# Early-fusion transformer block: the next image's conv and projection products go to a half bank of their own, ScalarE copies them out, and the set-up is reordered

## What was changed

The pieces' products leave `ROWS`. They go to `JOB`, the upper 256 columns of the bank `MISC`, whose lower half serves the small transposes; two semaphores of their own, `job_ready` and `job_free`, order them. ACT copies each product out one step later, in place of DVE. The two halves of the values are one product. The conv is issued in three parts of 4 taps at three different places; each part after the first starts with a matmul that puts the partial sum (`pt`, through the identity `idf`) back into the bank, and ACT copies `pt` out after each part. Every kind of work has its own head and step in the plans. PE waits on `job_free` ahead of a transpose in `MISC` where a product was issued shortly before. In the set-up, three memsets of the key stack go from DVE to POOL, those of the values come after the first bias, the first conv of `build` starts once the taps are copied, and the product of the sub-key biases comes between the first and the second conv.

```diff
...
+CONVS = ("conv0", "conv1", "conv2")
+TAPS_AT = -(-len(TAPS) // len(CONVS))
+SHARED_BANK = CONVS + ("rows", "cols", "keys", "values")
+PIECE = {"conv0": (2, 2), "conv1": (3, 2), "conv2": (3, 6), "rows": (4, 2), "norm": (4, 3), "cols": (5, 2), "keys": (5, 6),
+         "split": (5, 9), "values": (6, 6)}
+TEXT = {"norm": (1, 2), "cols": (2, 0), "keys": (2, 2), "split": (2, 9), "values": (2, 6)}
 NONE = {}
...
-ONE = {0: (("conv", "a"),), 1: (("rows", "a"),), 3: (("cols", "a"),), 4: (("keys", "a"),),
-       7: (("values", "a", 0), ("values", "a", 1))}
-LAST = {0: (("conv", "a"),), 1: (("rows", "a"), ("conv", "b")), 2: (("cols", "a"), ("rows", "b")), 3: (("keys", "a"),),
-        4: (("values", "a", 0), ("values", "a", 1), ("cols", "b")), 5: (("keys", "b"),),
-        6: (("values", "b", 0), ("values", "b", 1))}
...
+ONE = {"a": PIECE}
+FIRST = {"t": TEXT, "a": dict(PIECE, conv0=(2, 8))}
...
+LAST = {"a": {"conv0": (2, 0), "conv1": (2, 2), "conv2": (2, 6), "rows": (2, 8), "norm": (2, 9), "cols": (3, 6), "keys": (3, 8),
+              "split": (3, 10), "values": (4, 0)},
+        "b": {"conv0": (3, 2), "conv1": (4, 2), "conv2": (4, 6), "rows": (4, 8), "norm": (4, 9), "cols": (5, 6), "keys": (5, 8),
+              "split": (5, 9), "values": (6, 0)}}
...
+
+
+    return 2 * NCH * h + 2 * sum(h > at + 1 for heads in SUB_HEADS for at in heads)
+
+
+def later(at):
+
+    return (at[0], at[1] + 1) if at[1] + 1 < XCH else (at[0] + 1, 0)
 
 
...
@@ -348,6 +379,7 @@
         bank = [ctx.enter_context(nc.psum_tensor(f"bank{i}", [P, 512], F32)) for i in range(8)]
         RB, XB, PV, UP, MISC = bank[0:2], bank[2:5], bank[5], bank[6], bank[7]
         ROWS, SCORES = bank[0:3], bank[3:5]
+        JOB = MISC[:, Q:2 * Q]
 
 
...
@@ -793,6 +823,11 @@
                             bass.IndirectOffsetOnAxis(ap=idx[a][0:rows, col:col + 1], axis=0),
                         ).then_inc(rows_in[2 * (j % RING) + k // 8], 16)
 
+            pool.memset(kst[:, :, NTOK:NPAD], 0.0).then_inc(set_pool, 1)
+            pool.wait_ge(set_pool, 1)
+            pool.memset(kst[SHIFT:P, :, 0:NTOK], 0.0).then_inc(set_pool, 1)
+            pool.wait_ge(set_pool, 2)
+            pool.memset(kst[SHIFT:SHIFT + 3, :, 0:NTOK], 1.0).then_inc(set_pool, 1)
             gather(0, True, P)
             with pool.Fori(1, SUP - 1) as s:
                 gather(s, False, P)
@@ -817,13 +852,6 @@
                     c, hh = i // 2, i % 2
                     act.activation(ws4[:, 4 * hh:4 * hh + 4, c, :], bk_[:, :].rearrange("p (h e) -> p h e", e=NE),
                                    ACT.Copy).then_inc(set_act, 1)
-                act.wait_ge(set_pe, 3)
-                bs4 = brf[:, 0:FH * 2 * NE].rearrange("p (h c e) -> p h c e", h=FH, c=2)
-                for i, bk_ in enumerate((bank[0], bank[1], UP, MISC)):
-                    c, hh = i // 2, i % 2
-                    act.activation(bs4[:, 4 * hh:4 * hh + 4, c, :], bk_[0:3, :].rearrange("p (h e) -> p h e", e=NE),
-                                   ACT.Copy).then_inc(set_act, 1)
-
             def build(b):
                 def tok(n):
...
@@ -831,9 +859,18 @@
                     act.activation(h_t[:, n * TSTEP:(n + 1) * TSTEP], XB[n % 2][:, 0:TSTEP], ACT.Identity,
                                    bias=cols[:, 2:3]).then_inc(tok_copied, 1)
 
-                if zero(b):
-                    act.wait_ge(set_dve, SETUP_DVE)
+                def sub_biases():
+
+                    act.wait_ge(set_pe, 3)
+                    bs4 = brf[:, 0:FH * 2 * NE].rearrange("p (h c e) -> p h c e", h=FH, c=2)
+                    for i, bk_ in enumerate((bank[0], bank[1], UP, MISC)):
+                        c, hh = i // 2, i % 2
+                        act.activation(bs4[:, 4 * hh:4 * hh + 4, c, :], bk_[0:3, :].rearrange("p (h e) -> p h e", e=NE),
+                                       ACT.Copy).then_inc(set_act, 1)
+
+                act.wait_ge(set_dve, SET_COLS)
                 tok(0)
+                sub_biases()
                 tok(1)
                 for c in range(NCH):
                     w, nt = CW[c], CT[c]
@@ -859,6 +896,8 @@
                         act.wait_ge(kparts_ready, b * NCH + c)
                     act.activation(work_f[:, 0:w], MISC[:, 0:w], ACT.Identity, bias=cols[:, 1:2]).then_inc(kf_ready, 1)
                     act.wait_ge(v_ready, b * NCH + c + 1)
+                    if c == 0:
+                        act.wait_ge(set_dve, SETUP_DVE)
                     full = w // P
                     last = act.activation(v4[:, 4 * c:4 * c + full, :, 0:E],
...
@@ -873,6 +912,36 @@
                 act.wait_ge(hrow_stored[1], dma_count(b, NCH - 2))
 
             def supertile(g, b, s, att, sel, left, taken, ahead, plan, q, n, jobs):
+                todo = Pieces(plan, b, q, n, jobs)
+
+                def free(kind, slot):
+
+                    m, w = (P, P) if slot == "t" else (PT, PTOK)
+                    u = todo.unit(slot)
+                    act.wait_ge(job_ready, todo.job(kind, slot) + 1)
+                    if kind == CONVS[0]:
+                        act.activation(pt[:, :], JOB[:, 0:PTOK], ACT.Identity, bias=cols[:, 2:3]).then_inc(job_free, 1)
+                    elif kind in CONVS:
+                        act.activation(pt[:, :], JOB[:, 0:PTOK], ACT.Copy).then_inc(job_free, 1)
+                    elif kind == "rows":
+                        if not zero(u):
+                            act.wait_ge(unit_normed, u)
+                            act.wait_ge(rows_stored, u * 16)
+                        act.activation(prow[0:PT, :, :].rearrange("p t d -> p (t d)"), JOB[0:PT, 0:2 * D], ACT.Copy).then_inc(job_free, 1)
+                    elif kind == "cols":
+                        if not zero(u):
+                            act.wait_ge(xt_stored, u * 16)
+                        act.activation(pxt[:, 0:w], JOB[:, 0:w], ACT.Copy).then_inc(job_free, 1)
+                    elif kind == "keys":
+                        if not zero(u):
+                            act.wait_ge(unit_split, u)
+                        act.activation(pkey[:, 0:w], JOB[:, 0:w], ACT.Identity, bias=cols[:, 1:2]).then_inc(job_free, 1)
+                    else:
+                        if not zero(u):
+                            act.wait_ge(values_stored, u * 16)
+                        nt = 1 if slot == "t" else 2
+                        act.activation(pval[0:m, 0:nt, :].rearrange("p t d -> p (t d)"), JOB[0:m, 0:nt * D], ACT.Copy).then_inc(job_free, 1)
+
                 def gexp(j, f):
 
...
@@ -965,12 +1036,6 @@
                 def step(ins):
                     dve.wait_ge(set_dve, ts(ins.then_inc(set_dve, 1)))
 
-                step(dve.memset(kst[:, :, NTOK:NPAD], 0.0))
-                step(dve.memset(kst[SHIFT:P, :, 0:NTOK], 0.0))
-                step(dve.memset(kst[SHIFT:SHIFT + 3, :, 0:NTOK], 1.0))
-                step(dve.memset(vals_sb[:, :, :], 0.0))
-                step(dve.memset(v4[:, 0:NT - 1, :, E:E + 1], 1.0))
-                step(dve.memset(v4[0:NTOK - (NT - 1) * P, NT - 1, :, E:E + 1], 1.0))
                 step(dve.memset(mneg[:, :, :], 0.0))
                 step(dve.memset(ones3[:, :], 1.0))
                 dve.wait_ge(const_in, 16 * N_CONST)
@@ -978,6 +1043,9 @@
 
                 dve.wait_ge(set_pe, 1)
                 step(dve.tensor_tensor(cols[:, 2:3], PV[:, 0:1], cols[:, 3:4], ALU.add))
+                step(dve.memset(vals_sb[:, :, :], 0.0))
+                step(dve.memset(v4[:, 0:NT - 1, :, E:E + 1], 1.0))
+                step(dve.memset(v4[0:NTOK - (NT - 1) * P, NT - 1, :, E:E + 1], 1.0))
 
                 dve.wait_ge(set_act, 11)
...
@@ -1210,42 +1278,21 @@
 
 
-                def job(kind, slot, part=0):
-
-                    at, turn = order.job(kind, slot, part)
-                    m, w = (P, P) if slot == "t" else (PT, PTOK)
-                    dve.wait_ge(r_ready, at + 1)
+                def split_keys(slot):
+
+                    u, w = todo.unit(slot), P if slot == "t" else PTOK
+                    tus.begin(u)
+                    dve.wait_ge(job_free, todo.job("keys", slot) + 1)
                     settled(dve)
-                    if kind == "conv":
-                        dve.tensor_scalar(pt[:, :], ROWS[turn][:, 0:PTOK], cols[:, 2:3], None, ALU.add).then_inc(r_free, 1)
-                    elif kind == "rows":
-                        if not zero(unit[slot]):
-                            dve.wait_ge(rows_stored, unit[slot] * 16)
-                        dve.tensor_copy(prow[0:PT, :, :].rearrange("p t d -> p (t d)"), ROWS[turn][0:PT, 0:2 * D]).then_inc(r_free, 1)
-                    elif kind == "cols":
-                        if not zero(unit[slot]):
-                            dve.wait_ge(xt_stored, unit[slot] * 16)
-                        dve.tensor_copy(pxt[:, 0:w], ROWS[turn][:, 0:w]).then_inc(r_free, 1)
-                    elif kind == "keys":
-                        tus.begin(unit[slot])
-                        if not zero(unit[slot]):
```

(183 more changed lines are left out.)

137 lines of the change are left out of this document (63 added, 74 removed).

## What the kernel has to compute

```python
h = _L0_tok_ref(x, conv_w, conv_b, lin_w, lin_b)   # five shifts, 2x2 patches: 3136 tokens of 128
h = jnp.concatenate([h, txt], axis=1)              # 3264 tokens for each of 4 images
h = h + attn(_layernorm(h))                        # 8 heads of 16, softmax over all 3264 keys
h = h + ffn(_layernorm(h))                         # 8 heads, two top-8 of 128, top-8 of their 64 sums,
                                                   # 64 rows of w_down and w_up for each token:
#   out = sum_k gelu(q . w_down[i_k]) * softmax(best)_k * w_up[i_k]
```

## Baseline

| | before |
|---|---|
| time, median of 3 (lowest, highest) | 8941.27 us (8929.94, 8950.03) |
| profiled execution: time, span | 8927.66 us, 8925.8 us |
| PE busy, share | 7734.4 us, 87% |
| DVE busy, share | 7646.2 us, 86% |
| ACT busy, share | 5491.8 us, 62% |
| POOL busy, share | 6408.8 us, 72% |
| granted TensorE clock, mean | 0.948 of full speed |
| chain that ended last, by engine | PE 32%, DVE 29%, POOL 18%, issue 17% |
| the same chain within the first 260 us, largest line | PE bank L1481 (conv of `build`) 26.7% |

### Profiler output for the unedited kernel

The page is one execution under the profiler, slowest core; times in us unless marked ns, Lnnn a source line. Parts: engine busy times, 40 slices in busy tenths (PEclk is TensorE's granted clock), DMA queues, the critical chain, the costliest instruction groups (busy, mean ns, idle before and its releaser), DMA issues.

```text
span 8925.8 us, 202874 instructions
## 1 busy us (share of the span) xinstructions
PE 7734.4 (87%) x47971; PEld 3278.9 (37%) x47971; DVE 7646.2 (86%) x36497; ACT 5491.8 (62%) x13569; POOL 6408.8 (72%) x6660
## 2 busy tenths in 40 slices
PE   6988889889889888888888988988988888888873
PEld 3433333333333333333333333333333333333331
DVE  5888888888888898889898888888888888888873
ACT  1666666666666666666566666666666666666652
POOL 0377777777777777777767777777777777777777
PEclk8999999999999999999999999999999999999996
DMA  4143443435434444433633433434453333333332
GB/s 99 56 123 113 116 118 114 119 115 132 125 100 116 119 116 115 119 115 115 150 89 115 120 115 115 120 115 116 128 132 95 111 111 113 111 112 112 111 106 82
DMA packets 579089, 1009.35 MB, mean 113 GB/s; under 512 B 240313, under 2 KB 359036, under 8 KB 577660
## 3 DMA queue, kind: packets, MB, share of 16 engines
q0 software_dynamic: 315392, 856.06, 33.4%
q1 hardware_dynamic: 262396, 138.57, 6.2%
HBM read 948.35 MB, written 45.71 MB: 111 GB/s over the span
## 4 chain that ended last, share of the span: by engine, by line
PE 32%; DVE 29%; POOL 18%; issue 17%; ACT 1%; SPq 1%; DVEq 1%; DMA 0%; ACTq 0%; POOLq 0%
POOL gathered L791 18%; DVE mxp L1167 8%; PE bank L1553 7%; PE bank L1674 7%; PE bank L1704 5%; PE bank L1578 5%; DVE gathered L1101 4%; DVE shared L1302 3%; PE bank L1596 2%; DVE xd L1101 2%; DVE shared L1297 2%; PE bank L1632 2%; DVE p L1321 1%; DVE oneh L1338 1%; DVE picked L1340 1%
## 5 line engine op out<-in xcount | busy, mean ns | idle before, releaser
L791 POOL DMA_INDIRECT gathered<-in_table,idx x6656 | 6408.6, 963 | 2501.4 <-issue 2046.8
L919 ACT ACTIVATE probs<-bank 128x512 f32<-128x512 f32 x5408 | 3162.3, 593 | 2252.5 <-PE bank L1704 2149.8
L1167 DVE TENSOR_REDUCE mxp<-bank 128x1 f32<-128x512 f32 (+1 forms) x5824 | 3477.6, 634 | 487.1 <-PE bank L1578 414.6
L1578 PE MATMUL bank<-key_stack,query_stack 96*128 96x512 bf16 (+1 forms) x5824 | 2071.8, 375 | 787.5 <-DVE mxp L1167 686.5
L887 ACT ACTIVATE gathered<-gathered,gv 128x128 f32<-128x128 f32 x6656 | 2352.5, 392 | 236.0 <-DVE gv L1149 217.7
L1704 PE MATMUL bank<-query_stack,key_stack 128*128 128x256 bf16 x10816 | 2115.5, 281 | 84.9 <-issue 80.6
L1553 PE MATMUL bank<-gathered,idf 128*128 128x512 f32 x3328 | 1949.9, 672 | 180.4 <-ACT gathered L887 167.5
L1101 DVE CUSTOM_DVE_ANT_0 gathered<-x2c,gathered 128x128 f32<-128x128 f32 x6656 | 1804.2, 279 | 252.1 <-DMA gathered<-in_table,idx 249.7
L1674 PE MATMUL bank<-probs,values 128*32 128x256 f32 x21632 | 1929.2, 405 | 0.1
L1704 PEld LDWEIGHTS bank<-query_stack,key_stack 128*128 128x128 bf16 x10816 | 878.7, 102 | 2009.3 <-issue 1653.9
L1578 PEld LDWEIGHTS bank<-key_stack,query_stack 96*128 96x128 bf16 x5824 | 578.8, 99 | 1189.8 <-DVE mxp L1167 973.9
(11 more groups left out here) (158 smaller groups left out, 4469.7 us busy)
## 6 DMA issues: line engine op xcount, KB each, us to landing
gathered<-in_table,idx POOLq DMA_INDIRECT x6656
piece_slab<-in_x SPq DMA_DIRECT2D x36, 560.0 KB
query_stack<-q_parts SPq DMA_DIRECT2D x1248, 16.0 KB
key_stack<-key_cols SPq DMA_DIRECT2D x144, 84.0 KB
q_parts<-qparts SPq DMA_DIRECT2D x52, 192.0 KB
key_cols<-piece_parts SPq DMA_DIRECT2D x42, 168.0 KB
hres<-h_rows SPq DMA_DIRECT2D x52, 128.0 KB
out_rows<-ostage SPq DMA_DIRECT2D x104, 64.0 KB
```

Of the source, the lines that this page charges most:

```text
L791: pool.indirect_dma_start(gat[0:rows, (j % RING) * PAIR + k, :], None, table, bass.IndirectOffsetOnAxis(ap=idx[a][0:rows, col:col + 1], ax ...
L919: act.activation(probs[:, n % 4, :], SCORES[n % 2][:, :], ACT.Exp, scale=E ** -0.5)\
L1167: dve.tensor_reduce(mxp[:, a, c:c + 1], ROWS[turn][:, 0:CW[c]], AX_X, ALU.max).then_inc(r_free, 1)
L1578: pe.matmul(ROWS[turn][:, 0:CW[c]], qst[0:SROWS, head, a * P:(a + 1) * P], kst[0:SROWS, head, c * CH:c * CH + CW[c]], start=True, stop=Tru ...
```

## Expected

It took no engine as full in the supertiles: PE and DVE wait on each other through the ring of three row-score banks. 8941 - 60 (supertiles) - 28 (set-up) gave near 8853 us, range 8785 to 8925.

## Measured

Run time went down by 1.3%.

| | before | after |
|---|---|---|
| time, median (lowest, highest) | 8940.62 us (8929.94, 8950.03) | 8821.88 us (8811.99, 8836.06) |
| ratio, 95% interval | | 0.9869 [0.985, 0.9888] |
| span of the profiled execution | 8925.8 us | 8826.9 us |
| busy: PE, DVE, ACT, POOL | 7734, 7646, 5492, 6409 us | 7806, 7543, 5576, 6429 us |
| granted clock, mean | 0.948 | 0.944 |

A forecast was written before the change was run, and what follows sets the result against it.

The forecast's parts named there:

- 28 us for the set-up: In the set-up, the first conv, at 58.65 us though its taps are copied at 26.8, starts earlier and carries through: 28 us gained.
- 60 us for the supertiles: Over 39 supertiles with pieces, a net gain of 1.5 us each, about 60 us in all.
- a delay of a few us: In the set-up, the bias work inside the two convs delays the first norm by a few us; 28 us still gained.
- The cap of 3.9 us a supertile: Supertiles with pieces take 165.7 us, without 161.8; the pieces' work costs 3.9 us each, 152 in all, limiting the gain.
- Nothing is full: In the supertiles PE is busy 1773 and DVE 1764 of 2000 us; they wait on each other through three row-score banks.
- The forecast of 1.5 us: In each of 39 supertiles, the net gain out of the 3.9 us that the pieces' work costs.
- The copies and their waits, 2.3 us + 4.1 us off DVE: Per piece, six copies leave DVE, about 2.3 us, with its waits for the last conv tap, 2.0, and keys, 2.1.
- the 2.0 us for the conv: Per piece, DVE's wait for the last conv tap, 51.0 / 26 = 2.0 us, goes away with the copies.
- The strongest way to the other side: If PE paces the supertiles, added matmuls and waits on ACT cost 2.5 us each: about 9010 us; slower given 0.06.
- 0.37 us for each of the two matmuls: Per piece, PE gains two matmuls that put the partial conv back, 0.37 us each.

## Review

### Why the prediction held, and which of its steps did not

The prediction was 8853 us in a range of 8785 to 8925, faster; measured were 8822 us against 8941. It had 28 us for the set-up and 60 us for the supertiles, 88 in all; measured were 119.

**The main cause of the outcome.** The largest single part is the reordered set-up, in which the first conv starts at 27.45 us instead of 58.65: alone it made the kernel 47 us faster. Of 99 us between the two profiled spans, 29 lie ahead of the second supertile, 25.5 in the first supertiles of the second and third image, and 42.5 in the 35 other supertiles with pieces, 1.2 us each. The 25.5 us come mostly from a wait of PE on one load: the conv that meets it, issued a head later and nothing else changed, gave 18 us. The two runs together give 65 of the 119 us. Of the 42.5 us, 14 came with the set-up alone too, in supertiles whose instructions were those of before; the other 29 us, 0.8 us a supertile, are what the half bank, ACT's copies and the new places gave there. They gave it together only. With the copies put back on DVE and all else changed, the kernel took 8962 us, more than before, so within this change ACT's copies are worth about 140 us (1.0027 - 0.9869 of 8932 us). In that run PE stood 121 us of 4000 before transposes in the shared bank until DVE had copied, and with ACT's copies not at all. How much of the 140 us is DVE's time and how much is that wait stays open, and so does what ACT's copies would give without the half bank.

**The set-up, 28 us forecast, was right for its own stretch.** The chain there ran mostly on PE's convs, so with the first conv 31 us earlier the second supertile came 29.3 us earlier; for the norm behind the bias work, from which a delay of a few us was forecast, PE waited 1.65 us. With the set-up reordered alone, it came 30.1 us earlier, and the kernel took 47 us less, since supertiles with unchanged instructions also took other times, up to 1.1 us each. That part wasn't foreseen, and no run here shows what causes it.

**The cap of 3.9 us a supertile was a wrong premise.** The forecast was that all the pieces' work costs 3.9 us in each of 39 supertiles (they are 38), and that the change gives back 1.5 of them. The 3.9 us were the difference between a supertile with pieces, 165.7 us, and one without, 161.8 us. But the two are held by different engines. Without pieces POOL's gathers follow one another with no wait at all, 128 of them every 1.26 us; with an eighth of the gathers left out these supertiles fell to 150.2 us. With pieces they hardly moved, from 164.6 to 163.8 (means in the middle of the first image). For PE and DVE the pieces cost about 163.8 - 150.2 = 13.6 us, not 3.9, and POOL's stream hid the rest. "Nothing is full" was read off busy shares: POOL's 72% leaves out the 0.3 us of "issue" that belong to every gather. The forecast of 1.5 us came near the measured 1.2 us out of a cap that didn't exist, and with the set-up's share taken off, 0.8 us are left. That the sum of 60 us for the supertiles fell near the measured 70 is luck: 25.5 of the 70 come from a wait that it did not know of.

**The copies and their waits, 2.3 us + 4.1 us off DVE, were counted as if they went away.** The work did: put back on DVE, its 2.9 us a supertile, with PE's waits on them, cost 2.9 to 4.3 us. Of the waits, the 2.0 us for the conv were a mean of 26 in which a single one of 14.4 us stood, behind the late load; the others were 1.5 us. And the waits did not go away: DVE's idle time in 4000 us went from 459 to 477 us, and its maxima waited 298 us for row scores instead of 195. The distances between the heads' first exponentials show the same; in us, means of seven supertiles of the first image, and, in the last row, of eight of the last image:

| head | 0 | 1 | 2 | 3 | 4 | 5 | 6 | 7 | sum |
|---|---|---|---|---|---|---|---|---|---|
| before | 22.2 | 19.9 | 21.7 | 21.3 | 17.0 | 19.8 | 18.7 | 23.9 | 164.6 |
| set-up alone | 22.2 | 19.9 | 21.1 | 21.3 | 16.8 | 19.0 | 18.7 | 23.7 | 162.7 |
| after | 18.6 | 19.8 | 19.3 | 23.6 | 15.3 | 20.8 | 23.0 | 21.9 | 162.4 |
| copies on DVE | 18.2 | 19.7 | 19.8 | 24.9 | 16.2 | 22.4 | 23.4 | 21.8 | 166.4 |
| no pieces, before, 14 of 16 gathers | 17.5 | 19.3 | 18.5 | 19.8 | 16.1 | 18.3 | 18.7 | 22.0 | 150.2 |

Heads 0, 2, 4 and 7, which gave up the conv, the norm, the keys and the values, gained 9.7 us; heads 3, 5 and 6, to which two parts of the conv, the keys and the values went, lost 7.6. The change mostly moves work of a loop that is in balance, and keeps the small rest; in this image the set-up alone, which moves no piece's work, came to within 0.3 us of it.

**Not seen: PE's wait on the first slab.** In the kernel before PE waited 20.4 us in two waits for the slab (the input rows) of a new image's first piece. Moving that one conv by a head in the kernel before gave 18 us. The plan in the diff moves it from head 0 to head 2, which could be read before; the prediction averaged over all supertiles.

**The strongest way to the other side, about 9010 us if PE paces, did not come.** PE's two added matmuls are there, 32.9 us in 26 pieces, 1.3 us each supertile, with 13.6 us of waits. The forecast had 0.37 us for each of the two matmuls; that is the mean of one instruction, and the trace has two for each (x104 for 26 pieces). The price was too low and still did not matter, as PE's idle time in 4000 us fell from 442 to 359 us. The clock was a little lower: in the 12 supertiles of the third image TensorE was at 1.2 instead of 2.4 GHz for 15.1 us each, against 11.9 before. No run shows that the change did that; in the last image, where no pieces are and both kernels take 2084.5 us, it was 17.7 against 15.0. In one supertile of the kernel after, PE idled 2.0 us late in head 7, waiting for DVE's maxima, and the clock fell to 1.2 GHz 1.1 us after that. The Trainium skill, in "TensorE: Matmul & The Clock Gate", section "What's actually happening", says that the slow state is the default and activity releases it; the trace agrees as far as the fall follows an idle stretch.

### What to carry to other kernels

Before two stretches of a kernel are subtracted to price the work in which they differ, it must be shown that the same engine holds both: thin out one engine's work and see which of them moves. An engine at 72% busy can be the pace if each of its instructions is followed by a fixed "issue" gap; look at the distance from start to start, and at whether it ever waits for another. And look for the single long wait (times 2, longest 11 us) before averaging over all iterations: one line of the plan was worth 18 us, well over half of the 29 us that the new bank, the copies and the parts gave in the 35 other supertiles. A gain of 1 us in an iteration needs a second look too: here iterations with the same instructions moved by up to 1.1 us of 164 when only the set-up ahead of them changed.

### What the hardware showed that was not expected

DVE's casts stood still while POOL's memset ran. In the kernel before, with no memset beside them:

```profile
47.16 0.23 DVE L977 CAST idb<-idf 128x128 bf16<-128x128 f32 x1
...
47.81 1.35 DVE L984 CAST gathered<-gathered 3x2304 bf16<-3x2304 f32 x1
```

The cast of the identity took 0.23 us before and 10.25 us after, and it ended at 23.28 us, with POOL's memset that ended at 23.20. The cast of the 3x2304 row took 1.35 us before; after, it took 5.04 us and ended at 46.32, 1.2 us behind the memset that ended at 45.11. Those 3.7 us lie on the chain to the first norm, but PE waited for that norm 1.65 us only, so they can have cost the kernel no more than that. DVE's own memset of the values beside the same memset of POOL took 3.10 us as before. The Trainium skill, in "SBUF — State Buffer", section "Who interferes with whom", says that a cast of DVE can take a port pair which it shares with GpSimd, and that whichever comes second is blocked until the other's instruction is over; the trace agrees for the casts.
